# One interleaved stage for norm, V, first projections and first maxima, and weight rounding on GpSimd

## The diff under test

`ln_v` and the barrier behind it go: the norm, the transposes, V (now evicted by ScalarE in halves of 512 columns), the projections of pairs 0 and 1 and pass A of pair 0 are one order of work inside `attn`. Of V, 16 of 32 halves are spread over pass A. The constant rows of the first set of Q and K tiles are written before pass A, those of the other two sets within the loop. In the rounding GpSimd now multiplies and converts to int16, and VectorE bounds, once every fourth tile from tile 168 on. Of the 96 magnitudes 48 come before the loop and 48 in it. The copy of pairs 2 to 7's first-attention projection weights to DRAM in bf16 goes; GpSimd loads these weights directly. The output projection's weights get a place of their own and are loaded during the second attention.

```diff
 # TensorE, in attn (turn, values moved in from ln_v; banks SB for turn, one bank per half for values)
+                turn(0)
+                turn(1)
+                project_first(0)
+                for v in range(8):
+                    values(v)
+                turn(2)
+                project_first(1)
+                for v in range(8, 16):
+                    values(v)
+                turn(3)
+                project_first(2)
+                project_first(3)
+                v, m, ns = 16, 0, len(slots)
+                pe.wait_ge(S["wqk1"], n.up("wqk1", 16))
+                for i in range(ns):
+                    while v < 16 + v_upto(i, ns):
+                        values(v)
+                        v += 1
+                    while m < p_upto(i, ns):
...
+                    maxima(0, i)
 # ScalarE
+                deviations(0)
+                deviations(1)
+                evict(0)
+                evict(1)
+                take(0, 0, 0)
+                for v in range(8):
+                    take_values(v)
+                    if causal:
+                        magnitudes(1)
...
-                    if causal and t < 96 and t % 3 == 0:
+                    if causal and t < 144 and t % 3 == 0:
                         magnitudes(1)
...
-                    if causal and t >= 112 and t % 5 == 2 and (t - 112) // 5 < 96:
-                        rounded((t - 112) // 5)
 # VectorE
+                def bounded(w):
+                    dve.wait_ge(S["q_mul"], w + 1)
+                    if w >= 2:
+                        dve.wait_ge(S["q_out%d" % (w % 2)], 16 * (w // 2))
+                    dve.tensor_scalar(wtr[w % 2][:, :], w16[w % 2][:, :], -1.0, 1.0,
+                                      ALU.max, ALU.min).then_inc(S["q_pos"], 1)
...
+                    if t < 32 and t % 4 == 2:
+                        pad(1 + t // 16, t // 4 % 4)
-                    if causal and t == 110:
+                    if causal and t == 160:
                         magnitude()
+                    if causal and t >= 168 and t % 4 == 0 and (t - 168) // 4 < 96:
+                        bounded((t - 168) // 4)
 # GpSimd
             def integers():
+                pool.wait_ge(S["q_rcp"], 1)
                 for i in range(96):
+                    if i in (0, 10, 24, 38):
+                        weight_qk(True, 4 + (0, 10, 24, 38).index(i))
                     if i + 2 < 96:
                         fetch(96 + i + 2)
...
-                    pool.tensor_scalar(q[:, :], w16[:, :], -1.0, 1.0, ALU.max, ALU.min).then_inc(S["q_pos"], 1)
-                    pool.wait_ge(S["q_pos"], i + 1)
-                    pool.dma_start(wpart(i)[1], q[:, :]).then_inc(S["q_out%d" % (i % 2)], 16)
+                    if i >= 2:
+                        pool.wait_ge(S["q_pos"], i - 1)
+                    pool.tensor_scalar(w16[i % 2][:, :], win[i % 3][:, :], thr[:, 4 + m:5 + m], None,
+                                       ALU.mult).then_inc(S["q_mul"], 1)
+                    if i:
+                        store(i - 1)
...
             for i in range(98):
-                if i == 20:
-                    pool.dma_start(wqk_st, wqk_a_in[2:NPAIR]).then_inc(S["wst"], 16)
+                if i in (56, 80):
+                    weight_qk(True, 2 if i == 56 else 3)
                 fetch(i)
...
-            pool.dma_start(WPRJ[:, :], wproj_in).then_inc(S["wprj"], 16)
+            for c in range(2, NPAIR):
+                weight_qk(False, c)
+                if c == 2:
+                    pool.dma_start(WPRJ[:, :], wproj_in).then_inc(S["wprj"], 16)
```

More of the change, by code:

```diff
@@ L242, in build_nc @@
     wq_end = cur[0]
-    w16 = sb("w16", [128, D], I16, at=offs["stg"])
+    w16 = [sb("w16", [128, D], I16, at=offs["stg"]), w16b]
+    WPRJ = sb("WPRJ", [128, NIC * D], BF16, at=offs["win0"])
     qall = sb("qall", [128, 128 * 3], F32, at=offs["wtr0"])
@@ L253, in build_nc @@
     qtot = sb("qtot", [128, 3], F32)
+    mx = sb("mx", [128, NTT * 2 * 4], F32)
+    negm = sb("negm", [128, 4 * 8], BF16)
+    mT = [sb("mT%d" % i, [8, 128], BF16) for i in range(4)]
     assert cur[0] <= offs["xnf"] + 4 * D
@@ L352, in attn, with turn, values @@
                 burst0 = n.now("burst")
-                rep = 0 if causal else NPAIR
+                f = 0 if causal else 1
+                rep = NPAIR * f
+                def turn(g):
+                    G = 4 * f + g
+                    pe.wait_ge(S["lxh"], 4 * G + 4)
+                    for ic in range(NIC):
+                        if 8 * G + ic >= 2:
+                            pe.wait_ge(S["lcp"], 8 * G + ic - 1)
+                        for j in range(4):
+                            mm = pe.matmul(SB[ic % 2][:, j * 128:(j + 1) * 128],
+                                           xh[G % 2][:, j * D + ic * 128:j * D + (ic + 1) * 128], ident[:, :],
+                                           start=True, stop=True)
+                        mm.then_inc(S["ltr"], 1)
+                def values(v):
+                    tt, nn = divmod(v, 2)
+                    if v % 8 == 0:
+                        pe.wait_ge(S["lcp"], 32 * f + 8 * (v // 8) + 8)
+                    if v == 0:
+                        pe.wait_ge(S["wv"], 16 * (f + 1))
+                    if 32 * f + v >= 2:
+                        pe.wait_ge(S["vcp"], 32 * f + v - 1)
+                    for ic in range(NIC):
+                        mm = pe.matmul(VB[nn], actT[:, ic * T + tt * 128:ic * T + (tt + 1) * 128],
+                                       WV[:, ic * D + nn * 512:ic * D + (nn + 1) * 512],
+                                       start=(ic == 0), stop=(ic == NIC - 1))
+                    mm.then_inc(S["vmm"], 1)
                 def project_qk(c, k, ic, bank):
@@ L365, in maxima @@
                     qt, ch = slots[i]
-                    ps = AB[n.now("slot") % 2]
+                    ps = (AB if c else AB0)[n.now("slot") % 2]
                     if n.now("slot") >= 2:
@@ L397, in score @@
                     c0 = first_col(qb, kt)
+                    if i == 0 and c < 3:
+                        pe.wait_ge(S["pads"], 12 * f + 4 * (c + 1))
+                    if t == 0:
+                        pe.wait_ge(S["aread"], n.now("slot"))
                     if kt == 0:
@@ L427, in value, with project_first @@
                               skip_group_check=True).then_inc(S["pv"], 1)
-                pe.wait_ge(S["pads"], 12 * (1 if causal else 2))
-                for c in range(2):
-                    if c == 0:
+                def project_first(qn):
+                    if qn == 0:
                         pe.wait_ge(S["wqk0"], n.up("wqk0", 16))
[L435 to L454, removed]
@@ new lines, in project_first @@
+                    pe.wait_ge(S["lcp"], 32 * f + 8 * qn + 8)
+                    for k in (qn, 4 + qn):
+                        if n.now("burst") >= 2:
+                            taken(n.now("burst") - 2)
+                        for ic in range(NIC):
+                            project_qk(0, k, ic, k // 4)
+                        n.up("burst")
+                turn(0)
[3 more added lines that the diff above has]
+                    values(v)
@@ new lines, in attn @@
+                turn(2)
[12 more added lines that the diff above has]
+                    while m < p_upto(i, ns):
+                        k, ic = divmod(m, NIC)
+                        if ic == 0:
+                            taken(n.now("burst") - 2)
+                        project_qk(1, k, ic, k % 2)
+                        if ic == NIC - 1:
+                            n.up("burst")
+                        m += 1
+                    if i == 0:
+                        pe.wait_ge(S["lcp"], 32 * f + 32)
+                    maxima(0, i)
@@ L455, in attn @@
+                pe.wait_ge(S["vcp"], 32 * (f + 1))
                 group = -1
@@ L674, in grand_totals, with attn @@
                     act.wait_ge(S["q_all"], m + 1)
-            def ln_v(f):
+            def attn(causal):
+                tiles = b_tiles(causal)
+                _, pev = p_due(causal)
+                nb, nt = len(tiles), NPAIR * len(tiles)
+                f = 0 if causal else 1
+                sB0, pv0, norm0, rec0 = n.now("sB"), n.now("pv"), n.now("norm"), n.now("rec")
                 def deviations(g):
@@ L693, in evict, with take_values, take @@
                         act.wait_ge(S["ltr"], 8 * G + ic + 1)
-                        to, ps = actT[:, ic * T + g * 512:ic * T + (g + 1) * 512], PA[:, ic % 4 * 512:(ic % 4 + 1) * 512]
+                        to = actT[:, ic * T + g * 512:ic * T + (g + 1) * 512]
                         if f:
-                            act.activation(to, ps, AF.Copy).then_inc(S["lcp"], 1)
+                            act.activation(to, SB[ic % 2], AF.Copy).then_inc(S["lcp"], 1)
                         else:
-                            act.activation(to, ps, AF.Identity, scale=gammaT[:, ic:ic + 1],
```

(149 more changed lines are left out.)

146 lines of the change are left out of this document (21 added, 125 removed).

## What the kernel has to compute

```python
x = x + attn_a(layernorm(x))      # own layer norm inside, causal, 16 heads of 64, no output projection
x = x + ffn(layernorm(x))
x = x + attn_b(layernorm(x))      # not causal, with output projection
x = x + ffn(layernorm(x))         # the same weights again

def attn(x, w_qkv):               # x: 2048 x 1024
    q, k, v = heads(x @ w_qkv.T)
    return softmax(q @ k.T / 8 [+ causal mask]) @ v

def weight_quant(w):              # three weights of 4096 x 1024
    scale = 1 / clip(mean(abs(w)), 1e-5)
    return clip(round(w * scale), -1, 1) / scale
def ffn(x):                       # act_quant: rows to 8-bit integers
    h = silu(act_quant(x) @ weight_quant(w_gate).T) * (act_quant(x) @ weight_quant(w_up).T)
    return act_quant(h) @ weight_quant(w_down).T
```

## The kernel as it stood

| | before |
|---|---|
| median of the runs | 4051.29 us (4045.63 to 4124.59) |
| profiled execution | 4058.9 us, span 4057.4 us |
| TensorE busy | 3189.0 us (79%) |
| VectorE busy | 2249.8 us (55%) |
| ScalarE busy | 1937.8 us (48%) |
| GpSimd busy | 515.7 us (13%) |
| first exponential of the first attention | at 296.3 us |
| last transfer of x, added to the first attention's output | at 1066.68 us |
| load of x for the second attention | from 1941 us |
| load of the output projection's weights | at 3133.73 us |

### Profiler output for the unedited kernel

How to read it: one execution, slowest core, us unless ns; L and a number is a source line. 1 busy time by engine, 2 the same in 40 slices (tenths; PEclk the granted TensorE clock), 3 DMA queues, 4 the chain that set the end, 5 groups by cost and what they waited for, 6 DMA issues and landing times.

```text
span 4057.4 us, 53344 instructions; the slowest of 8 cores (4009.8 to 4057.4 us)
## 1 busy us (share of the span) xinstructions
PE 3189.0 (79%) x13963; PEld 1269.2 (31%) x14240; DVE 2249.8 (55%) x3000; ACT 1937.8 (48%) x3292; POOL 515.7 (13%) x402
## 2 busy tenths in 40 slices
PE   2547778777568889998457888888886588989998
PEld 1212222222224434443222222222222233434443
DVE  4355555554256846442558777677770556664542
ACT  2267776767433524321102767677787034342321
POOL 0021577778100000000000000000000000000000
PEclk9778888887679999999688989899998799999898
DMA  6574354334534444445400000000000634454534
GB/s 163 110 242 141 103 133 128 128 124 142 179 129 144 161 156 156 151 161 172 135 6 6 6 1 6 6 6 1 1 1 21 208 135 138 154 168 149 175 132 161
DMA packets 122953, 450.15 MB, mean 111 GB/s; under 512 B 15312, under 2 KB 15568, under 8 KB 122192
## 3 DMA queue, kind: packets, MB, share of 16 engines
q1 hardware_dynamic: 85360, 306.20, 22.3%
q0 software_dynamic: 37312, 140.53, 12.2%
HBM read 402.50 MB, written 61.87 MB: 114 GB/s over the span
## 4 chain that ended last, share of the span: by engine, by line
PE 56%; DVE 12%; issue 10%; DMA 9%; ACT 8%; POOL 4%; SPq 1%; DVEq 0%; ACTq 0%; POOLq 0%
PE PA L405 9%; PE PA L425 7%; PE PA L555 7%; PE PB L555 7%; PE PA L594 6%; PE PB L594 5%; PE PB L382 5%; PE PA L357 5%; ACT E L770 4%; POOL wtr L1282 3%; DVE mx L967 2%; PE PB L330 2%; PE PB L503 1%; DMA betaT<-beta 1%; ACT sil L836 1%
## 5 line engine op out<-in xcount | busy, mean ns | idle before, releaser
L967 DVE TENSOR_REDUCE mx<-PB 128x2 f32<-128x1024 f32 (+2 forms) x832 | 946.9, 1161 | 452.6 <-PE PB L382 325.9
L770 ACT ACTIVATE E<-PA 128x512 bf16<-128x512 f32 (+3 forms) x1664 | 909.2, 570 | 417.0 <-PE PA L405 291.7
L425 PE MATMUL PA<-E,Vp 128*128 128x512 bf16 (+3 forms) x1583 | 645.4, 408 | 74.5 <-DVE QB L950 39.4
L555 PE MATMUL PA<-xT,WGU 128*128 128x512 bf16 x2005 | 465.6, 391 | 41.7 <-DVE tgb L1207 32.8
L555 PE MATMUL PB<-xT,WGU 128*128 128x512 bf16 x2006 | 464.9, 392 | 23.3 <-DVE tgb L1207 10.8
L405 PE MATMUL PA<-QA,KA 65*128 65x512 bf16 (+1 forms) x832 | 353.4, 426 | 124.1 <-ACT E L770 118.1
L357 PE MATMUL PA<-actT,WQK 128*128 128x512 bf16 x999 | 336.7, 402 | 88.8 <-DVE QB L943 57.5
L405 PE MATMUL PA<-QB,KB 128*128 128x512 bf16 (+3 forms) x809 | 316.7, 393 | 97.4 <-ACT E L770 95.2
L382 PE MATMUL PB<-KA,QA 64*128 64x512 bf16 (+2 forms) x832 | 342.3, 411 | 42.2 <-DVE mx L967 31.2
L1282 POOL TENSOR_SCALAR wtr<-w 128x1024 bf16<-128x1024 int16 x96 | 347.9, 3624 | 100.0 <-ACT w L737 98.8
L382 PE MATMUL PB<-KB,QB 64*128 64x512 bf16 (+2 forms) x832 | 343.9, 413 | 0.0
(11 more groups left out here) (139 smaller groups left out, 3004.2 us busy)
## 6 DMA issues: line engine op xcount, KB each, us to landing
WGU<-wgu_t SPq DMA_DIRECT2D x256, 512.0 KB, 3.6
WD<-wd_t SPq DMA_DIRECT2D x128, 512.0 KB, 3.6
win<-wg POOLq DMA_DIRECT2D x64, 512.0 KB, 5.1
win<-wu POOLq DMA_DIRECT2D x64, 512.0 KB, 4.5
win<-wd POOLq DMA_DIRECT2D x64, 512.0 KB, 4.1
X<-x SPq DMA_DIRECT2D x8, 2048.0 KB, 24.3
wgu_t<-wtr POOLq DMA_DIRECT2D x64, 256.0 KB, 3.0
X<-x2scr SPq DMA_DIRECT2D x8, 2048.0 KB, 32.5
```

Source lines behind the costliest of these rows:

```text
L425: pe.matmul(OB[group % 2][:, c0:512], Vc[:, kt, c, 64 * hl:64 * hl + 128], E[t % 4][:, c0:512], start=(kt == 0), stop=last, skip_group_che ...
L555: mm = pe.matmul(GU[G % 2][:, b * 512:(b + 1) * 512], WGU[K % 3][:, u * D + ic * 128:u * D + (ic + 1) * 128], xT[G % 2][:, ic * 512:(ic + ...
L770: act.activation(E[t % 4][:, c0:512], SB[t % 2][:, c0:512], AF.Exp, scale=0.125).then_inc(S["exp"], 1)
L967: dve.tensor_reduce(mx4[:, qt, :, ch], ps[:, :, 0:w], AXX, ALU.max).then_inc(S["aread"], 1)
```

## A guess before measuring

Each front ran three steps in turn, bound by TensorE, by memsets and evictions, or by VectorE; GpSimd's multiplication decided the causal loop. Gains of 60 + 60 + 21 + 25 = 166 us gave 3885 us, range 3800 to 3980.

## On the chip

Faster: a run takes 4.2% less time than it did.

The changed kernel took 3874.88 us (median, 3872.93 to 3876.59) against 4048.46 us of the kernel before on the same chip: ratio 0.9578, 95% interval 0.9559 to 0.9597. The forecast was 3885 us, in a range of 3800 to 3980. In some executions the cores of one die or of both show a lower granted clock and the time is longer: the ratios leave these out, the median times do not.

A forecast was written before the change was run, and what follows sets the result against it.

The forecast's parts named there:

- the three places of the gain: Both attentions' starts (60 + 60 us), the load of the output weights (21 us) and the causal loop (25 us).
- the fronts: Start to first exponential of each attention: interleaving, fewer early magnitudes and no weight staging gain 60 us in each.
- the causal loop: First attention's loop: ScalarE loses the rounding, VectorE waits for GpSimd every fourth score tile; a gain of 25 us.
- the output weights: Output projection: their load, 20.88 us of the chain, is issued early and goes, counted as 21 us.
- The open point: Causal loop, GpSimd's multiplication: at the clip's 3.6 us no gain for 384 of 640 tiles; if shorter, perhaps 60 us.
- The slower case: Causal loop: GpSimd's multiplication takes 7.2 us, twice the clip's time, giving some 4250 us; chance of a slower kernel 0.04.
- a lower clock may take something back: Whole kernel: a lower clock under denser work would take back less than the 7.2 us multiplication; no size given.

## Review

### Why the prediction was right

The time forecast, 3885 us, is 10 us above the measured 3874.88. The direction and the three places of the gain were right, but not the sizes of the terms: 19 us too little for the fronts and 14 for the causal loop, against 10 too much for the output weights and a second loop 20 us longer that was not in the sum. That the total came so near is in part luck.

**Main cause.** The gain of 174 us comes from two places, with about 139 and 39 us. The way to the first exponential of the two attentions became 87 and 52 us shorter, because TensorE no longer waits there for memsets, magnitudes and other engines' stages. The causal loop became 39 us shorter, because the rounding is divided anew (GpSimd multiplies, VectorE bounds) and no longer goes back and forth between ScalarE and GpSimd, whose bound made up 22.8% of the chain through these tiles. By itself the new division is worth more: put alone into the kernel before, it shortened this loop from 773 to 707 us and the whole from 4048.8 to 3988.3. It is the largest single piece that was run by itself. With the old division put back into the changed kernel the loop took 804 us instead of 734, at GpSimd's pace. The second loop, 20 us longer, took part of the gain back.

**The fronts: forecast 60 + 60 us, measured 87 and 52.** The step was that interleaving V, projections and pass A hides one under the other, and that of 200 us in the second attention, with 133 of TensorE work, some 140 would be left. Hiding them works, and gives less than said: with the old order back inside the changed kernel the fronts grew by only 25 and 13 us. Three other parts of the change carry the rest:

- In the second front of the kernel before, TensorE stood still for 28.9 us between V and the first projection, until the last of twelve memsets behind the barrier. Moving these memsets beside V in the kernel before, and nothing else, shortened the fronts by 17 and 15 us and the whole from 4040.8 to 4003.8. There VectorE still evicted V beside them and TensorE waited 10.0 us for it; in the change ScalarE evicts V. The forecast named the memsets, without pricing them or seeing that the projection does not need them.
- In the first front the magnitudes count more than the order. 64 of them instead of 48 ahead of the loop moved the first exponential from 209 to 249 us, with 224 GB/s moving: 2.5 us a piece, of which ScalarE's pass is 1.24 and waiting for transfers most of the rest. The forecast had seen the 64 and 48 and gave them no price of their own. The copy of the other projection weights, which it also counted here, was not put back by itself.
- In the second front V also ends earlier. On one core (core 5) it ended 107 us after the load of x began, with the old order put back into the changed kernel, against 118 before. In the kernel before the second group's x came after 25 us instead of 17, and VectorE waited another 4.7 us for the third group's before it normed the second. These 11 us and the 28.6 us of the wait on this core make the 39.6 us that its second front stayed shorter with the old order.

These parts overlap and do not simply add.

**The rounding: forecast 25 us, measured 39 net and 66 by itself.** The open point was GpSimd's multiplication. At 3.6 us I expected no gain from it, at less perhaps 60 us, and took a number between. It takes 2.85 us, and GpSimd does not pace the loop: VectorE waited for it for 4.3 us in all, and 447 us for 384 tiles is 1.16 us a tile, where 1.27 was feared. ScalarE became 102 us less busy and VectorE 47 us more; how much is this, how much GpSimd's shorter instruction and how much the second int16 buffer was not run apart. Of the 66 us the changed kernel keeps 39. Its loop also holds 16 more magnitudes and eight memsets, yet taking either out gave only 5 and 4 us, and the granted clock was 0.84 to 0.88 over the causal loop, against 0.87 to 0.89 with the rounding alone. The changed kernel also rounds every fourth tile instead of every fifth, and GpSimd loads weights between its roundings; neither was run apart. How the 27 us split was not settled.

**The output weights: forecast 21 us, measured about 11 on the chain.** Their 20.88 us are gone from it, but the load of x that ran beside them then shows with 10.22 us. The stretch from that load to the end agrees: it took 892 and 894 us in the two runs on the kernel before that kept the late load (memsets moved, rounding alone), and 883 to 885 in the changed kernel and all runs on it. The kernel before itself took 900, at a clock of 0.90 on two cores over that stretch and 0.92 to 0.94 on the others, so of the 17 us the clock may have some. The step that failed is taking a wait's length for its gain without asking what waits next behind it.

**Not in the sum: the second loop, 20 us longer.** It was left alone but for eight memsets and one load, and went from 943 to 963 us. Moving the memsets out left it at 960. Putting the old division of the rounding back, far ahead of it, brought it to 948 with the very same instructions, at a granted clock of 0.91 to 0.93 on the cores instead of 0.89 to 0.92. And the new division alone, put into the kernel before, made that kernel's own second loop longer, 956 us. So the 20 us follow the clock, and the clock follows the division of the rounding some 1000 us earlier; how, is open. The forecast had said that a lower clock may take something back, and gave no number.

**The slower case**, a multiplication at 7.2 us, did not come: 2.85 us.

### What to carry to other kernels

Before pricing an interleaving, look in the waits for the single longest idle time of the bounding engine in that stretch, and ask whether what it waits for is needed there at all: TensorE stood still for 28.9 us before a projection that read nothing of what it waited for, and moving twelve memsets gave 15 us there, where the order of three stages gave 13. Work taken off an engine that stands in the inner hand-off (here ScalarE, between score and value products), together with its waits for a slower engine, can be worth it though a third engine is loaded for it: the kernel became 60 us shorter with ScalarE 102 us less busy and VectorE 47 us more. The chain showed which engine's instruction held the loop. And a removed wait is worth its length less the next wait that stood beside it.

### What the runs showed of the hardware

GpSimd's cost depends on the form at one element count. 128x1024 took 2.85 us as one multiplication from f32 to int16 and 3.62 us as two bounds from int16 to bf16. VectorE did the same two bounds in 0.40 us at best, ScalarE the multiplication in 1.14. The Trainium skill, GPSIMD Engine Reference, 4.1 Engine selection, advises VectorE for elementwise work on a tile; the bounds here agree, 0.40 against 3.62 us. The same row calls an operation with one input roughly line-rate on GpSimd; for these two, which also convert the type, the measured 2.85 and 3.62 us stand against it.

VectorE's bound ranged from 0.40 to 1.78 us for one shape, beside GpSimd's multiplications, which kept to 2.85 us with few exceptions. The Trainium skill, GPSIMD Engine Reference, 1. Specifications, says that the two engines share SBUF interfaces and contend there when a VectorE instruction runs in a 2-port mode or has two SBUF inputs; this spread would fit it, and no run here took GpSimd away to show it.

A memset of one row of 2048 bf16 elements took as long as one of 64 rows, 1.77 us.

TensorE's granted clock, a mean given as a share of the higher of its two levels, 2.4 GHz, moved with changes elsewhere. With the rounding on ScalarE it was 0.83 (kernel before) and 0.80 (division put back) over the rounding tiles, without it 0.92 and 0.86. In the second loop the same instructions took 947 us at 0.92 and 979 at 0.89 on the slowest cores. Over one traced execution of each of the eight kernels this loop took 938 to 948 us (medians of the cores, clock 0.91 to 0.93) in the three in which ScalarE does the rounding's multiplication, and 956 to 974 us (0.89 to 0.92) in the five in which GpSimd does, though the rounding ends some 1000 us before. Why the clock differs there was not tried.
